# Attention over 32 batch rows on one core: two PSUM banks that change roles each half step, ScalarE's program written out, the low half of x formed by GpSimd

## The chip, the cores and the metric

The kernel runs on one core of a Trainium2 chip. The core has TensorE (matrix products into PSUM), VectorE, ScalarE, GpSimd (which here works on tiles in SBUF alone) and SyncE, which issues most DMAs. Each engine has its own instruction queue, in order, and they meet through semaphores. The metric is the device time of one execution in microseconds, lower is better.

## The reference, cut to what matters

The input x is 32 x 256 x 128. The first part is causal attention within each of the 32 batch rows (16 heads of 64, rotary turns of q and k), between two layer norms and with a residual. The second part is a transformer block (attention over the batch dimension and a mixture of experts), which the change leaves as it is.

```
def _L0_attn_ref(x, W_in, b_in, W_out, b_out):
    proj = x @ W_in.T + b_in
    ...
    q = _rope(q, sin, cos)
    k = _rope(k, sin, cos)
    att = jnp.einsum('bhqd,bhkd->bhqk', q, k) * jnp.asarray(scale, x.dtype)
    ...
    att = jax.nn.softmax(att, axis=-1)
    y = jnp.einsum('bhqk,bhkd->bhqd', att, v)
    return y @ W_out.T + b_out

x = x + _layernorm(_L0_attn_ref(_layernorm(x, axis=-1), ...), axis=-1)
x = x + _layernorm(_L0_ffn_ref(_layernorm(x, axis=-1), ...), axis=-1)
```

## The kernel before, in words

The first part (`attention_part`) works through the batch rows one after another, in a pipeline over several rows. A step(b) of every engine's program covers batch row b and has four turns of the loop over s; each has two places, 2s and 2s + 1, so eight places ("half steps") in all. A unit is a pair of heads; there are eight units in a batch row.

At place n of step(b) TensorE issues **projection n** of batch row b + 1 (`project_qk`, line 617): six matmuls, three terms for each of two blocks of 128 features, since x and the weights are split into a high half rounded to fp32r and a low half. Even n is q, odd n is k. All projections go to the bank `qk_p`. VectorE turns each (`turn`, line 500, two instructions per projection: bias, then times cosine and sine), SyncE swaps the halves by DMA, GpSimd adds both (`add_turned`, line 312). Because there is one bank, projection n waits for turn n - 1 (semaphore `turned`).

Behind projection n stands the **side job** of place n, from the list `SIDE_JOB = ["v2", "v3", "out0", None, "out1", "xT", "v0", "v1"]`. All of them go to the bank `side_p`. v0 to v3 are quarters of the value projection (line 643), emptied by ScalarE (`copy_values`, line 373). out0 and out1 are the two halves of the output projection of batch row b - 1 (line 626), emptied by VectorE, which adds the bias (`add_bias`, line 526, semaphore `out_step`). xT is the transpose of the normalised x of batch row b + 2 (line 636): ScalarE copies its high half (line 416) and VectorE forms the low half as the difference (`low_half_x`, line 488, semaphore `x_lo`). A side job waits until the side job before it has been emptied (`wait_side_free`).

Around these TensorE has the transposes of the probabilities (`turn_probs`, line 668, copied by ScalarE at line 380), the scores of two units (line 657), whose maxima VectorE takes (line 511) before ScalarE's exponentials (line 393), and the product with the values (line 680, copied by ScalarE at line 386). GpSimd weighs the probabilities with the reciprocal of their sums (lines 319 and 322, behind VectorE's line 519). `transposes n` below are those that stand ahead of projection n.

The order of VectorE's queue matters here. In turn s it is: maxima of two units, (in s = 3 the low half of x), reciprocal, turn 2s, then for s = 0 the end of batch row b - 2, for s = 1 `normalise_end` (line 482, two instructions, which normalise x of batch row b + 2) and after it `add_bias` of out0, for s = 2 `add_bias` of out1, for s = 3 the statistics of the output; then turn 2s + 1 and the other reciprocal.

VectorE's program is written out for all 32 batch rows. The others have the first and last rows written out and a loop over pairs of rows in between (`steps`), in which a wait on a count needs a register.

Of the kernel before, what the change touches and what calls it, by code (L numbers as in the profile page):

```python
# [45 lines left out]
HI, LO = 0, 1  # L46
# [46 lines left out]
def attention_part(nc, x, w_qkv, w_out, bias_qk, bias_v, bias_out, turns, identity, masks, x1, second):  # L93
# [5 lines left out]
    with ctx:  # L99
        def sb(name, shape, dt=F32):  # L100
            return ctx.enter_context(nc.sbuf_tensor(name, shape, dt))
# [27 lines left out]
        rstd_in = sb("rstd_in", [128, TILES])  # L129
        x_norm = sb("x_norm", [128, TILES, D])  # L130
        x_hl = [sb(f"x_hl{i}", [D, 2, COLS], F32R) for i in range(2)]
        turned_ab = [sb(f"turned_ab{i}", [128, 2, 2, COLS]) for i in range(4)]
# [41 lines left out]
        xT_ready = sem("xT_ready")  # L174
        x_hi = sem("x_hi")
        x_lo = sem("x_lo")
        qk_ready = sem("qk_ready")
# [25 lines left out]

        def first_row(row):
            return row.static and row.number() == 0

        def projection_bank(row, n):

            return turned_p[:, 0:512] if first_row(row) and n % 2 else qk_p[:, :]

# [9 lines left out]

        def wait_side_free(pe, b, place):

            n, at = place, b
            while True:
                n -= 1
                if n < 0:
                    n, at = n + PAIRS, at + -1
                job = SIDE_JOB[n]
                if job and side_row(job, at).exists():
                    row = side_row(job, at)  # L230
                    if job[0] == "v":
                        return wait(pe, v_copied, row.count(4, int(job[1]) + 1))
                    if job[0] == "o":
                        return wait(pe, out_step, row.count(6, int(job[3]) + 1))
                    return wait(pe, x_lo, row.count(1, 1))
                if at.static and at.number() < -3:
                    return
# [66 lines left out]
        def _(pool):  # L304
            def add_turned(row, n):
# [39 lines left out]
        def _(act):  # L345
# [21 lines left out]
            def copy_values(row, job):  # L367

                half, t = divmod(int(job[1]), 2)
                act.wait_ge(v_ready, row.count(4, int(job[1]) + 1))  # L370

                wait(act, heads_ready, (row + -2).count(PAIRS, PAIRS))
                act.activation(v_sb[row.parity][:, t, half * 512:half * 512 + 512], side_p[:, :],
                               ACT.Copy).then_inc(v_copied, 1)
# [25 lines left out]
            def step(b):  # L400
# [5 lines left out]
                def empty_side(place):  # L406
                    job = SIDE_JOB[place]
                    if not job or not side_row(job, b).exists():
                        return
                    if job[0] == "v":  # L410
                        copy_values(side_row(job, b), job)
                    if job[0] == "x":
                        act.wait_ge(xT_ready, new.count(1, 1))

                        wait(act, v_ready, (new + -1).count(4, 0))
                        act.activation(x_hl[new.parity][:, HI, :], side_p[:, 0:COLS], ACT.Copy).then_inc(x_hi, 1)

# [27 lines left out]

            steps(act, step)

        @block.vector
        def _(dve):
# [35 lines left out]

            def low_half_x(row):
                dve.wait_ge(x_hi, row.count(1, 1))
                dve.tensor_tensor(x_hl[row.parity][:, LO, :], side_p[:, 0:COLS],
                                  x_hl[row.parity][:, HI, :].bitcast(F32), ALU.subtract).then_inc(x_lo, 1)

            def turn(row, n):
# [5 lines left out]
                for c in range(2):  # L497
                    col = side * PAIRS + 2 * j + c
                    part = projection_bank(row, n)[:, c * COLS:(c + 1) * COLS].unsqueeze(1).to_broadcast([128, 2, COLS])
                    last = dve.scalar_tensor_tensor(out=turned_ab[n % 4][:, :, c, :], in0=part, scalar=bqk_sb[:, col:col + 1],  # L500
# [50 lines left out]
            def step(b):  # L551
# [7 lines left out]
                for s in range(STEPS):  # L559
                    row, u = unit(b, 2 * s, 2)  # L560
                    if row.exists():
                        maxima(row, u)
                        maxima(row, u + 1)
                    if s == 3 and new.exists():
                        low_half_x(new)
                    if row.exists():
# [26 lines left out]
        def _(pe):  # L593
# [14 lines left out]
            def project_qk(row, n):  # L608

                j, side = divmod(n, 2)  # L610
                bank = projection_bank(row, n)
                wait(pe, turned, row.count(8, n - 1 if first_row(row) else n))
                pe.wait_ge(x_lo, row.count(1, 1))
# [16 lines left out]
            def side_job(job, row):  # L630
                if job[0] == "o":
                    out_product(row, int(job[3]), range(PAIRS)).then_inc(out_ready, 1)
                elif job[0] == "x":
                    pe.wait_ge(ln_step, row.count(3, 3))
                    for t in range(TILES):
                        last = pe.transpose(side_p[:, 128 * t:128 * t + 128], x_norm[:, t, :], ident[:, :])
                    last.then_inc(xT_ready, 1)
                else:
                    pe.wait_ge(x_lo, row.count(1, 1))
                    half, t = divmod(int(job[1]), 2)  # L640
                    at = 2 * FEATS + 512 * half
                    for i, (of_w, of_x) in enumerate(TERMS):
                        last = pe.matmul(side_p[:, :], x_hl[row.parity][:, of_x, 128 * t:128 * t + 128], w_hl[:, of_w, at:at + 512],
                                         start=i == 0, stop=i == 2)
# [39 lines left out]
            def step(b):  # L684
                nxt = b + 1

                def side(place):
                    job = SIDE_JOB[place]
                    if job and side_row(job, b).exists() and not (job[0] == "o" and is_last(side_row(job, b))):
                        if job == "v0" and b.static and b.number() == -1:  # L690
                            pe.wait_ge(w_lo_values, 1)
                        wait_side_free(pe, b, place)
                        side_job(job, side_row(job, b))

                for s in range(STEPS):
# [28 lines left out]
                    if ending:  # L724
                        pe.wait_ge(turned, b.count(8, 8))
                        out_product(b, 1, range(0, 5))
# [726 lines left out]
```

## Time and profile before

| | us |
|---|---|
| median of 3 runs | 1720.48 (1719.2 to 1723.41) |
| the profiled execution | 1721.88 |
| its span, first to last instruction | 1720.1 |
| TensorE busy | 1617.3 (94%) |
| VectorE busy | 1434.8 (83%) |
| ScalarE busy | 1196.7 (70%) |
| GpSimd busy | 918.9 (53%) |

The first part takes the first six tenths of the span or so, the second part the rest. The profile has a page of groups of instructions, and its trace can be asked for a timeline of an engine (start, length, instruction, and what ended the idle time before it) and for the sum of what each engine waited for. Two things about reading it: a line of the timeline merges neighbouring instructions of one kind (x6 are six matmuls), and their starts are more exact than their ends, since instructions overlap on an engine.

### The profile page before, as it was taken

The numbers are of one execution on the slowest core, as the hardware profiler recorded it, in microseconds if no ns is written. First come the engines' busy times: TensorE is split into PE (matmuls) and PEld (weight loads), VectorE is DVE, ScalarE is ACT, GpSimd is POOL, SyncE is SP. The second block draws the span as 40 slices with busy tenths as digits, with TensorE's granted clock in tenths as the row PEclk, the third lists the DMA queues.
The fourth block names the chain that finished last, engine by engine and source line by source line (L and its number), as shares of the span: only waits on it lengthen the run. The fifth ranks groups of instructions, "written<-read, shape, count | busy, mean of one in ns | idle before, by whom it ended". The sixth has DMA issues, their size and how long they took to land. (4 is left out here: it accounts for less than half of the span.)

```text
span 1720.1 us, 47298 instructions
## 1 busy us (share of the span) xinstructions
PE 1617.3 (94%) x14562; PEld 1368.7 (80%) x14578; DVE 1434.8 (83%) x4945; ACT 1196.7 (70%) x3419; POOL 918.9 (53%) x1209
## 2 busy tenths in 40 slices
PE   6999999999999999999999994799999999999997
PEld 4788888888888888888888873688888888888886
DVE  6888889888888888898898866788888888888884
ACT  4788787787787887877877872456666665666652
POOL 4777676767777676767777662233233333223222
PEclk9999999999999999999999997899999999999998
DMA  4433333333233333333332321000100000000000
GB/s 133 114 106 83 79 82 80 77 81 81 73 83 77 78 83 77 80 82 77 80 81 73 81 55 31 14 1 21 29 28 18 18 18 18 18 18 18 23 23 13
DMA packets 104503, 99.15 MB, mean 58 GB/s; under 512 B 20689, under 2 KB 70610, under 8 KB 104146
## 3 DMA queue, kind: packets, MB, share of 16 engines
q1 hardware_dynamic: 103970, 97.38, 22.0%
q8 instruction: 41, 0.67, 0.2%
q10 hardware_dynamic: 432, 0.60, 0.1%
q14 instruction: 60, 0.49, 0.1%
HBM read 22.41 MB, written 8.39 MB: 18 GB/s over the span
## 5 line engine op out<-in xcount | busy, mean ns | idle before, releaser
L393 ACT ACTIVATE probs<-scores,neg_max 128x256 f32<-128x256 f32 (+1 forms) x1024 | 422.7, 429 | 74.2 <-DVE neg_max L511 71.4
L500 DVE SCALAR_TENSOR_TENSOR turned_ab<-qk_p,bqk_sb,turn_sb 128x512 f32<-128x512 f32 x504 | 354.5, 745 | 69.6 <-PE qk_p L617 67.8
L511 DVE CUSTOM_DVE_ANT_0 scores<-scores,mask_sb 128x256 f32<-128x256 f32 (+1 forms) x1024 | 328.8, 394 | 48.6 <-PE scores L657 48.5
L312 POOL TENSOR_TENSOR qk<-turned_ab,swapped_b 128x512 f32<-128x512 f32 x256 | 328.4, 1283 | 18.4 <-DMA swapped_b<-turned_ab 18.1
L319 POOL TENSOR_TENSOR probs<-probs,inv 128x256 f32<-128x256 f32 x256 | 157.3, 614 | 290.7 <-DVE inv L519 290.6
L380 ACT ACTIVATE probs_T<-turned_p 128x768 f32<-128x768 f32 x256 | 208.1, 813 | 95.6 <-PE turned_p L668 88.8
L1294 PEld LDWEIGHTS down<-w_sb,mid 128*128 128x128 f32 x2048 | 246.9, 192 | 30.4 <-DVE acc L1137 14.6
L1294 PE MATMUL down<-w_sb,mid 128*128 128x128 f32 x2048 | 252.9, 277 | 9.0 <-DVE acc L1137 6.5
L617 PE MATMUL qk_p<-x_hl,w_hl 128*128 128x256 f32 x1512 | 245.2, 298 | 10.6 <-DVE turned_ab L500 4.3
L322 POOL TENSOR_SCALAR probs<-probs,inv 128x256 f32<-128x256 f32 x512 | 240.0, 482 | 0.0
L1027 ACT ACTIVATE mid<-up 128x512 f32<-128x512 f32 x256 | 147.8, 607 | 122.2 <-PE up L1285 117.8
L617 PEld LDWEIGHTS qk_p<-x_hl,w_hl 128*128 128x128 f32 x1512 | 194.8, 189 | 44.6 <-issue 21.5
L668 PE MATMUL turned_p<-ident,probs 128*128 128x128 f32 x1536 | 211.2, 274 | 12.0 <-issue 9.5
L393 ACT ACTIVATION_READ_ACCUMULATOR probs<-scores,neg_max 128x1 f32 x1024 | 218.8, 214 | 0.0
L1137 DVE SCALAR_TENSOR_TENSOR acc<-down,gates,acc 128x128 f32<-128x128 f32 x512 | 142.9, 342 | 81.4 <-PE down L1294 79.8
L668 PEld LDWEIGHTS turned_p<-ident,probs 128*128 128x128 f32 x1536 | 176.1, 140 | 42.0 <-issue 24.6
L657 PE MATMUL scores<-qk 64*128 64x256 f32 (+1 forms) x2048 | 203.4, 338 | 1.5 <-POOL qk L312 1.5
L657 PEld LDWEIGHTS scores<-qk 64*128 64x128 f32 x2048 | 167.2, 188 | 34.9 <-issue 10.9
L680 PE MATMUL turned_p<-probs_T,v_sb 128*64 128x256 f32 (+1 forms) x2048 | 194.9, 332 | 0.0
L680 PEld LDWEIGHTS turned_p<-probs_T,v_sb 128*64 128x64 f32 x2048 | 126.7, 136 | 52.6 <-ACT probs_T L380 0.2
L511 DVE DVE_READ_ACCUMULATOR2_ANT neg_max<- 128x1 f32 x1024 | 145.4, 142 | 0.0
L1281 PE MATMUL up<-hn_hl,w_hl 128*128 128x512 f32 x256 | 116.6, 455 | 7.6 <-ACT mid L1027 7.6
(130 smaller groups left out, 2524.2 us busy)
## 6 DMA issues: line engine op xcount, KB each, us to landing
swapped_b<-turned_ab SPq DMA_DIRECT2D x1024, 64.0 KB, 2.0
x_in<-in_x SPq DMA_DIRECT2D x32, 128.0 KB, 2.2
x_res<-in_x SPq DMA_DIRECT2D x32, 128.0 KB, 2.2
x<-x_new SPq DMA_DIRECT2D x32, 128.0 KB, 1.9
xb<-x SPq DMA_DIRECT2D x16, 256.0 KB, 2.8
xr<-x SPq DMA_DIRECT2D x16, 256.0 KB, 2.9
out<-fin SPq DMA_DIRECT2D x64, 64.0 KB, 1.7
w_sb<-in_w SPq DMA_DIRECT2D x2, 1024.0 KB, 5.2
```

Source lines behind the costliest of these rows:

```text
L312: pool.tensor_tensor(qk[row.parity][:, side, 2 * j:2 * j + 2, :], turned_ab[n % 4][:, 0, :, :], swapped_b[n % 4][:, :, :], ALU.add).then_i ...
L319: pool.tensor_tensor(p[:, :, COLS:KEYS], p[:, :, COLS:KEYS], i[:, 1, :].unsqueeze(2).to_broadcast([128, 2, 128]), ALU.mult)
L322: last = pool.tensor_scalar(p[:, h, 0:COLS], p[:, h, 0:COLS], i[:, 0, h:h + 1], 1.0, ALU.mult, ALU.mult)
L380: act.activation(probs_T[u % 2][:, :], turned_p[:, 0:2 * KEYS], ACT.Copy).then_inc(probsT_copied, 1)
L393: last = act.activation(probs[u % 4][:, h, at:at + keys], scores[u % 2][:, h, at:at + keys], ACT.Exp, scale=-1.0, bias=neg_max[u % 4][:, t ...
L500: last = dve.scalar_tensor_tensor(out=turned_ab[n % 4][:, :, c, :], in0=part, scalar=bqk_sb[:, col:col + 1], in1=turn_sb[:, side, :, :], o ...
L511: last = dve.tensor_tensor_reduce(s, s, mask_sb[:, COLS - keys:COLS], -1.0, 3.0e38, ALU.add, ALU.min, neg_max[u % 4][:, t, h:h + 1])
L617: last = pe.matmul(bank[:, c * COLS:(c + 1) * COLS], w_hl[:, of_w, at:at + 128], x_hl[row.parity][:, of_x, :], start=c == 0 and i == 0, st ...
L657: last = pe.matmul(scores[u % 2][:, h, at:at + keys], q[of, first:first + 128], k[of, 0:keys], start=True, stop=True)
L668: last = pe.transpose(turned_p[:, h * KEYS + to:h * KEYS + to + 128], probs[u % 4][:, h, of:of + 128], ident[:, :])
L680: last = pe.matmul(heads_p[u % 2][64 * h:64 * h + 64, first:COLS], v[:, t, f:f + HEAD_DIM], p[:, at:at + COLS - first], start=t == 0, stop ...
L1294: last = pe.matmul(down[e % 2][:, t * D:(t + 1) * D], mid[e % 2][:, half, 128 * t:128 * t + 128], w2_sb[:, e, half, :], start=half == 0, s ...
```

## The change

- Two banks change roles. Projection n goes to `qk_p` for even n and to `side_p` for odd n; the side job of place n goes to the other bank. So projection n + 1 uses the bank of side job n, and side job n that of projection n - 1. `wait_bank_free` walks back through the places to what used the bank last and waits for its emptying. In the places with a job before them a projection now waits for that job's emptying, and a side job for the turn of the projection before.
- ScalarE copies the whole transpose of x to a new tile `x_T`, behind the copy of the high half, and GpSimd forms the low half from `x_T` (between its weighing and its rotation sum of the last s); VectorE's instruction for it is gone. The bank is free when `x_T` is copied.
- The value jobs wait for the low half only ahead of the term that uses it (v0), the sum of the biases has no wait for the turns.
- ScalarE's program is written out for all batch rows.

```diff
+        def projection_bank(n):
+            return side_p if n % 2 else qk_p
...
+        def job_bank(job):
+
+            return qk_p if SIDE_JOB.index(job) % 2 else side_p
+
+        def wait_bank_free(pe, b, projects, place):
+
+            n, at, projection = place, b, projects
             while True:
-                n -= 1
+                n, projection = n - 1, not projection
                 if n < 0:
                     n, at = n + PAIRS, at + -1
                 job = SIDE_JOB[n]
-                if job and side_row(job, at).exists():
+                if projection and (at + 1).exists():
+                    return wait(pe, turned, (at + 1).count(8, n + 1))
+                if not projection and job and side_row(job, at).exists():
                     row = side_row(job, at)
                     if job[0] == "v":
                         return wait(pe, v_copied, row.count(4, int(job[1]) + 1))
                     if job[0] == "o":
                         return wait(pe, out_step, row.count(6, int(job[3]) + 1))
-                    return wait(pe, x_lo, row.count(1, 1))
+                    return wait(pe, x_copied, row.count(1, 1))
...
+            def low_half_x(row):
+
+                pool.wait_ge(x_hi, row.count(1, 1))
+                pool.wait_ge(x_copied, row.count(1, 1))
+                pool.tensor_tensor(x_hl[row.parity][:, LO, :], x_T[:, :], x_hl[row.parity][:, HI, :].bitcast(F32),
+                                   ALU.subtract).then_inc(x_lo, 1)
...
+                        if s == 3 and ahead == 1 and (b + 2).exists():
+                            low_half_x(b + 2)
...
+                        act.activation(x_hl[new.parity][:, HI, :], job_bank(job)[:, 0:COLS], ACT.Copy).then_inc(x_hi, 1)
+                        wait(act, x_lo, new.count(1, 0))
+                        act.activation(x_T[:, :], job_bank(job)[:, 0:COLS], ACT.Copy).then_inc(x_copied, 1)
...
-            steps(act, step)
+            for number in range(-2, ROWS + 2):
+                step(Row(0, number))
...
-            def low_half_x(row):
-                dve.wait_ge(x_hi, row.count(1, 1))
-                dve.tensor_tensor(x_hl[row.parity][:, LO, :], side_p[:, 0:COLS],
-                                  x_hl[row.parity][:, HI, :].bitcast(F32), ALU.subtract).then_inc(x_lo, 1)
...
-                pe.wait_ge(turned, PAIRS)
...
-                wait(pe, turned, row.count(8, n - 1 if first_row(row) else n))
+                wait_bank_free(pe, row + -1, True, n)
                 pe.wait_ge(x_lo, row.count(1, 1))
...
-                    pe.wait_ge(x_lo, row.count(1, 1))
+                    pe.wait_ge(x_hi, row.count(1, 1))
...
+                        if job == "v0" and of_x == LO:
+                            pe.wait_ge(x_lo, row.count(1, 1))
```

TensorE before, places 2 and 3 of a batch row: projection 2, side job out0, the transposes, projection 3, the transposes of place 4.

```order
L617 MATMUL qk_p<-x_hl,w_hl 128x256 [waits x_lo,turned]
L617 MATMUL qk_p<-x_hl,w_hl 128x256 x5
L626 MATMUL side_p<-wout_sb,heads_T 128x128 [waits heads_done,v_copied]
L626 MATMUL side_p<-wout_sb,heads_T 128x128 x7
L668 MATMUL turned_p<-ident,probs 128x128 [waits heads_done,probsT_copied,weighed]
L668 MATMUL turned_p<-ident,probs 128x128 x5
L617 MATMUL qk_p<-x_hl,w_hl 128x256 [waits x_lo,turned]
L617 MATMUL qk_p<-x_hl,w_hl 128x256 x5
L668 MATMUL turned_p<-ident,probs 128x128 [waits heads_done,probsT_copied,weighed]
L668 MATMUL turned_p<-ident,probs 128x128 x5
```

TensorE after, the same places.

```order
L632 MATMUL qk_p<-x_hl,w_hl 128x256 [waits x_lo,v_copied]
L632 MATMUL qk_p<-x_hl,w_hl 128x256 x5
L641 MATMUL side_p<-wout_sb,heads_T 128x128 [waits heads_done,turned]
L641 MATMUL side_p<-wout_sb,heads_T 128x128 x7
L685 MATMUL turned_p<-ident,probs 128x128 [waits heads_done,probsT_copied,weighed]
L685 MATMUL turned_p<-ident,probs 128x128 x5
L632 MATMUL side_p<-x_hl,w_hl 128x256 [waits x_lo,out_step]
L632 MATMUL side_p<-x_hl,w_hl 128x256 x5
L685 MATMUL turned_p<-ident,probs 128x128 [waits heads_done,probsT_copied,weighed]
L685 MATMUL turned_p<-ident,probs 128x128 x5
```

The second L617 row with a wait (projection 3) had `qk_p` and waited for `turned`, the turn of projection 2. As L632 it has `side_p` and waits for `out_step`, VectorE's bias add of out0. Side job out0 waited for the value copies of the side job before and now waits for a turn. The order of the instructions is as before.

GpSimd before, around the last s of a batch row: weighing (L319, L322), rotation sum (L312).

```order
L319 TENSOR_TENSOR probs<-probs,inv 128x2x128 [waits inv_done]
L322 TENSOR_SCALAR probs<-probs,inv 128x256 x2
L312 TENSOR_TENSOR qk<-turned_ab,swapped_b 128x512 [waits scores_ready,turned,swapped0]
L319 TENSOR_TENSOR probs<-probs,inv 128x2x128 [waits inv_done]
L322 TENSOR_SCALAR probs<-probs,inv 128x256 x2
L312 TENSOR_TENSOR qk<-turned_ab,swapped_b 128x512 [waits scores_ready,turned,swapped1]
```

GpSimd after, the same stretch.

```order
L337 TENSOR_TENSOR probs<-probs,inv 128x2x128 [waits inv_done]
L340 TENSOR_SCALAR probs<-probs,inv 128x256 x2
L330 TENSOR_TENSOR x_hl<-x_T,x_hl 128x256 [waits x_copied,x_hi]
L323 TENSOR_TENSOR qk<-turned_ab,swapped_b 128x512 [waits scores_ready,turned,swapped0]
L337 TENSOR_TENSOR probs<-probs,inv 128x2x128 [waits inv_done]
L340 TENSOR_SCALAR probs<-probs,inv 128x256 x2
L323 TENSOR_TENSOR qk<-turned_ab,swapped_b 128x512 [waits scores_ready,turned,swapped1]
```

The low half of x (L330) has come in between a weighing and a rotation sum. It waits for both of ScalarE's copies of x.

## Rows read from the trace of the kernel before

**Rows 1.** By stretch: length, busy us (instructions) by engine, clock, DMA share, GB/s.

```profile
600.00:800.00 200.00, 197.36 (x1716) 165.16 (x1713) 175.36 (x664) 160.70 (x566) 140.79 (x204) 1.00 0.32 80
```

**Rows 2.** Waits from 300 to 900 us: sum, times, longest.

```profile
PEld qk_p L617 <- DVE turned_ab L500: 7.3, 19, 0.4
...
PEld side_p L643 <- DVE x_hl L488: 3.9, 19, 0.2
```

**Rows 3.** Timeline of TensorE: start, length, what, instructions merged, idle before.

```profile
602.51 0.97 PE L617 MATMUL qk_p<-x_hl,w_hl 128*128 128x256 f32 x6
...
603.32 0.86 PE L643 MATMUL side_p<-w_hl,x_hl 128*128 128x512 f32 x3
...
604.99 0.97 PE L617 MATMUL qk_p<-x_hl,w_hl 128*128 128x256 f32 x6
...
613.37 0.94 PE L617 MATMUL qk_p<-x_hl,w_hl 128*128 128x256 f32 x6
...
614.56 0.85 PE L668 MATMUL turned_p<-ident,probs 128*128 128x128 f32 x6 [0.25 <-issue]
...
621.47 0.96 PE L617 MATMUL qk_p<-x_hl,w_hl 128*128 128x256 f32 x6
...
626.40 0.98 PE L617 MATMUL qk_p<-x_hl,w_hl 128*128 128x256 f32 x6
...
627.38 0.96 PE L643 MATMUL side_p<-w_hl,x_hl 128*128 128x512 f32 x3
...
628.88 0.97 PE L617 MATMUL qk_p<-x_hl,w_hl 128*128 128x256 f32 x6
...
634.09 0.99 PE L617 MATMUL qk_p<-x_hl,w_hl 128*128 128x256 f32 x6
```

**Rows 4.** Timeline of VectorE, same batch row.

```profile
603.52 1.41 DVE L500 SCALAR_TENSOR_TENSOR turned_ab<-qk_p,bqk_sb,turn_sb 128x512 f32<-128x512 f32 x2 [0.29 <-PE qk_p L617]
...
611.48 1.41 DVE L500 SCALAR_TENSOR_TENSOR turned_ab<-qk_p,bqk_sb,turn_sb 128x512 f32<-128x512 f32 x2
...
612.81 1.68 DVE L482 TENSOR_SCALAR x_norm<-x_in,mv_in,rstd_in 128x128 f32<-128x128 f32 x2
...
614.41 0.28 DVE L526 TENSOR_TENSOR att<-side_p,ball_sb 128x128 f32<-128x128 f32 x1
...
621.10 0.29 DVE L526 TENSOR_TENSOR att<-side_p,ball_sb 128x128 f32<-128x128 f32 x1 [0.37 <-PE side_p L626]
...
626.90 0.42 DVE L488 TENSOR_TENSOR x_hl<-side_p,x_hl 128x256 fp32r<-128x256 f32 x1
```

**Rows 5.** Timeline of GpSimd, same batch row.

```profile
613.12 1.28 POOL L312 TENSOR_TENSOR qk<-turned_ab,swapped_b 128x512 f32<-128x512 f32 x1
...
625.54 1.27 POOL L312 TENSOR_TENSOR qk<-turned_ab,swapped_b 128x512 f32<-128x512 f32 x1
...
627.48 0.61 POOL L319 TENSOR_TENSOR probs<-probs,inv 128x256 f32<-128x256 f32 x1 [0.68 <-DVE inv L519]
```

**Rows 6.** Timeline of ScalarE, same batch row.

```profile
604.30 0.60 ACT L373 ACTIVATE v_sb<-side_p 128x512 f32<-128x512 f32 x1
...
613.65 0.81 ACT L380 ACTIVATE probs_T<-turned_p 128x768 f32<-128x768 f32 x1 [0.96 <-PE turned_p L668]
...
623.25 0.39 ACT L416 ACTIVATE x_hl<-side_p 128x256 fp32r<-128x256 f32 x1
...
625.19 0.47 ACT L393 ACTIVATE probs<-scores,neg_max 128x256 f32<-128x256 f32 x1 [0.83 <-DVE neg_max L511]
...
628.38 0.60 ACT L373 ACTIVATE v_sb<-side_p 128x512 f32<-128x512 f32 x1
```

**Rows 7.** Line 482 from 60 to 1000 us: count, ns min/median/max, first and last start.

```profile
L482 DVE TENSOR_SCALAR x_norm<-x_in,mv_in,rstd_in x58: 337/867/1341, 75.6 to 960.5; 128x128 f32<-128x128 f32 x58
```

**Rows 8.** Timeline of VectorE at the start of the program.

```profile
16.18 0.59 DVE L482 TENSOR_SCALAR x_norm<-x_in,mv_in,rstd_in 128x128 f32<-128x128 f32 x2
```

**Rows 9.** Timeline of TensorE at the end of the prologue.

```profile
28.81 1.91 PE L601 MATMUL turned_p<-wout_sb,bv_sb 128*1 128x128 f32 x16 [0.65 <-DVE turned_ab L500]
```

More of the change, by code:

```diff
@@ L130, in attention_part @@
         x_norm = sb("x_norm", [128, TILES, D])
+        x_T = sb("x_T", [D, COLS])
         x_hl = [sb(f"x_hl{i}", [D, 2, COLS], F32R) for i in range(2)]
@@ L175, in attention_part @@
         x_hi = sem("x_hi")
+        x_copied = sem("x_copied")
         x_lo = sem("x_lo")
@@ L202, in unit, with is_last, out_bank @@
             return b + (u + ahead) // PAIRS, (u + ahead) % PAIRS
[L204 to L209, printed above, removed]
+        def is_last(row):
+            return row.static and row.number() == ROWS - 1
+        def out_bank(row, t):
+            return qk_p if is_last(row) and t == 1 else side_p
+        def projection_bank(n):
+            return side_p if n % 2 else qk_p
         def side_row(job, b):
@@ L219, in out_bank @@
             return qk_p if is_last(row) and t == 1 else side_p
-        def wait_side_free(pe, b, place):
-            n, at = place, b
+        def job_bank(job):
+            return qk_p if SIDE_JOB.index(job) % 2 else side_p
+        def wait_bank_free(pe, b, projects, place):
+            n, at, projection = place, b, projects
             while True:
-                n -= 1
+                n, projection = n - 1, not projection
                 if n < 0:
@@ L372, in copy_values @@
                 wait(act, heads_ready, (row + -2).count(PAIRS, PAIRS))
-                act.activation(v_sb[row.parity][:, t, half * 512:half * 512 + 512], side_p[:, :],
+                act.activation(v_sb[row.parity][:, t, half * 512:half * 512 + 512], job_bank(job)[:, :],
                                ACT.Copy).then_inc(v_copied, 1)
@@ L415, in empty_side @@
                         wait(act, v_ready, (new + -1).count(4, 0))
-                        act.activation(x_hl[new.parity][:, HI, :], side_p[:, 0:COLS], ACT.Copy).then_inc(x_hi, 1)
+                        act.activation(x_hl[new.parity][:, HI, :], job_bank(job)[:, 0:COLS], ACT.Copy).then_inc(x_hi, 1)
+                        wait(act, x_lo, new.count(1, 0))
+                        act.activation(x_T[:, :], job_bank(job)[:, 0:COLS], ACT.Copy).then_inc(x_copied, 1)
                 for s in range(STEPS):
@@ L498, in turn @@
                     col = side * PAIRS + 2 * j + c
-                    part = projection_bank(row, n)[:, c * COLS:(c + 1) * COLS].unsqueeze(1).to_broadcast([128, 2, COLS])
+                    part = projection_bank(n)[:, c * COLS:(c + 1) * COLS].unsqueeze(1).to_broadcast([128, 2, COLS])
                     last = dve.scalar_tensor_tensor(out=turned_ab[n % 4][:, :, c, :], in0=part, scalar=bqk_sb[:, col:col + 1],
@@ L563, in step @@
                         maxima(row, u + 1)
-                    if s == 3 and new.exists():
-                        low_half_x(new)
                     if row.exists():
@@ L610, in project_qk @@
                 j, side = divmod(n, 2)
-                bank = projection_bank(row, n)
-                wait(pe, turned, row.count(8, n - 1 if first_row(row) else n))
+                bank = projection_bank(n)
+                wait_bank_free(pe, row + -1, True, n)
                 pe.wait_ge(x_lo, row.count(1, 1))
@@ L635, in side_job @@
                     for t in range(TILES):
-                        last = pe.transpose(side_p[:, 128 * t:128 * t + 128], x_norm[:, t, :], ident[:, :])
+                        last = pe.transpose(job_bank(job)[:, 128 * t:128 * t + 128], x_norm[:, t, :], ident[:, :])
                     last.then_inc(xT_ready, 1)
                 else:
-                    pe.wait_ge(x_lo, row.count(1, 1))
+                    pe.wait_ge(x_hi, row.count(1, 1))
                     half, t = divmod(int(job[1]), 2)
@@ L642, in side_job @@
                     for i, (of_w, of_x) in enumerate(TERMS):
-                        last = pe.matmul(side_p[:, :], x_hl[row.parity][:, of_x, 128 * t:128 * t + 128], w_hl[:, of_w, at:at + 512],
+                        if job == "v0" and of_x == LO:
+                            pe.wait_ge(x_lo, row.count(1, 1))
+                        last = pe.matmul(job_bank(job)[:, :], x_hl[row.parity][:, of_x, 128 * t:128 * t + 128], w_hl[:, of_w, at:at + 512],
                                          start=i == 0, stop=i == 2)
@@ L691, in side @@
                             pe.wait_ge(w_lo_values, 1)
-                        wait_side_free(pe, b, place)
+                        wait_bank_free(pe, b, False, place)
                         side_job(job, side_row(job, b))
@@ L724, in step @@
                     if ending:
-                        pe.wait_ge(turned, b.count(8, 8))
+                        pe.wait_ge(v_copied, b.count(4, 4))
                         out_product(b, 1, range(0, 5))
```

## The prediction

> **What bounds the kernel now.** The change touches the first part alone (attention over 32 batch rows), so I read that part, first by stretches of time. In a window from its middle [rows 1] TensorE is busy 197.4 of 200 us at full clock, VectorE 175.4, ScalarE 160.7, GpSimd 140.8. TensorE is the engine that has hardly a gap, so the next view is who waits for whom [rows 2]: over 19 rows of the batch (300 to 900 us) TensorE's weight loads for a projection waited 7.3 us for VectorE's turns, those of the values 3.9 us for VectorE's low half of x. That is 0.6 us of a batch row, so there is little to win. The length of a batch row is read from TensorE's timeline: projection 0 starts at 602.51 and again at 634.09 [rows 3], 31.58 us apart.
>
> The third view is one batch row instruction by instruction, on all engines [rows 3 to 6]. It has four steps of two half steps; I call them half steps 0 to 7, by the number n of the projection. Two things matter there. Half step 1: projection 1 (604.99) starts 0.06 after the end of turn 0 (603.52 + 1.41 = 604.93), so a consumer's end plus 0.06 is the price of a release. Half step 3: VectorE does turn 2 (611.48), then both normalisations of x (612.81, 1.68 for the two), then the bias add of side job out0 (614.41, 0.28) [rows 4], while TensorE has long gone on: its projection 3 started at 613.37 and waited for turn 2 alone.
>
> **The change, part by part.** *1. Odd projections move into the side bank.* Projection n+1 now stands behind whoever empties side job n, and side job n behind turn n-1; projection n+1 no longer waits for turn n. All eight places of a batch row:
> - Projection 3 is behind out0's bias add. In VectorE's order that add stands behind turn 2 and both normalisations. It ends at 614.41 + 0.28 = 614.69, so projection 3 can start at 614.75, where it started at 613.37: 1.38 later. A part of this was idle anyway: the transposes of half step 4 began at 614.56, 1.19 behind projection 3, because ScalarE's copy of the transposes before ended at 613.65 + 0.81 = 614.46 [rows 3, 6]. That copy doesn't depend on projection 3 and is done by then, so the distance shrinks to the 0.81 that a projection takes until the next block (602.51 to 603.32). The transposes start at 614.75 + 0.81 = 615.56, 1.00 late. Behind them in TensorE's queue stand the scores of two units, the weighing of values and projection 4; VectorE waits for the scores, and turn 3 itself, which began right behind the add, must now wait for projection 3 until 614.75 + 0.94 = 615.69, 1.0 late. Nothing later in the batch row gives it back, as TensorE runs without a gap through half steps 4 to 6.
> - Can VectorE be earlier at the bias add? It goes without a pause from turn 0 at 603.52, which waits for projection 0, to the add: 11.2 us. So the start of projection 3 hangs on projection 0 by a chain through VectorE, and an earlier projection 1 or 2 doesn't help. The new batch row is 614.75 - 602.51 = 12.24, and from there 634.09 - 613.37 - 0.38 = 20.34, together 32.58 against 31.58.
> - Projection 5 is behind out1's add, which ends at 621.10 + 0.29 = 621.39; plus 0.06 is 621.45, and it starts at 621.47 now. Nothing, with 0 to 0.1 as ends. This place shows what half step 3 would be without the normalisations.
> - Projection 1 was held by turn 0 until 604.99; now ScalarE's copy of v2 holds it, which ends at 604.30 + 0.60 = 604.90. One wait takes the other's place, and it isn't on the chain through VectorE.
> - Projection 7 was held by turn 6 until 628.88; now it is the copy of v0, which ended at 628.38 + 0.60 = 628.98. v0 itself no longer waits for the low half of x in its bank, so it starts at 626.40 + 0.81 = 627.21 and not 627.38, and its copy ends near 628.81: projection 7 at 628.83 to 628.87. I take -0.05; the ends are +0.15 (v0 gains nothing) and -0.13.
> - Projections 0, 2, 4 and 6 and the side jobs get waits for things that were over a half step or more before; the closest is side job v1 behind turn 6, which must be over before projection 7 already now: nothing.
>
> How often: the late bias add needs out0 and a normalisation in one batch row. The normalisations between 60 and 1000 us are 58, two in each of 29 batch rows [rows 7]. Neighbouring rows differ by a few hundredths in this distance, so I take 0.985: 29 x 0.985 = 28.6 us. Projection 7 gives 29 x -0.05 = -1.5.
>
> *2. Why the normalisations are so long.* The two take 1.68 us here and the same work took 0.59 at 16.18 us, when GpSimd's program hadn't reached its batch rows yet [rows 8]. GpSimd's rotation sum runs from 613.12 to 614.40 [rows 5], and the second normalisation ends right behind it. The median of 867 ns over all 58, with 1341 at most, says that this holds in nearly every row [rows 7]. GpSimd's order up to there is unchanged, and its sum hangs on the same reciprocal of VectorE as before, so I keep 1.68. With 0.59 instead, projection 3 would start at 613.66, inside the 0.38 that was idle anyway, and the 28.6 would be 0; that is rival A. The Trainium skill (SBUF — State Buffer, "Who interferes with whom") says that VectorE and GpSimd share a port pair as an exclusive lock, that tensor_scalar can need it, and that whichever starts first has it for its whole instruction while the other is blocked. By that rule, the trace agrees: this is a price of 1.1 us that a new consumer of the add pays each time, where a cost counted from the instruction alone would see none.
>
> *3. ScalarE copies x in full* (32 times). The copy of its high half is such an operation, at 623.25, 0.39 long. A second one pushes the next copy of transposes by 0.3 to 0.4; after that ScalarE idles 0.83 for VectorE's maxima (625.19) [rows 6], which covers it. Nothing, up to 0.4 each if the cover is gone.
>
> *4. The low half moves from VectorE to GpSimd.* VectorE loses 0.42 at 626.90, right ahead of a turn that needs projection 6, which isn't over before 626.40 + 0.98 = 627.38: no gain. GpSimd gets about 0.61 (its 128x256 sum at 627.48 took that) ahead of the rotation sum at 625.54 (1.27 long), which then ends at 627.42, before its next work at 627.48 [rows 5]. Hidden with nothing to spare; were it not, 0.0 to 0.3 a row on GpSimd, which idles before most of its weighings.
>
> *5. ScalarE's program written out.* VectorE's already is, and its 175.4 us of 200 show no waits of its own. ScalarE loses register instructions ahead of its waits. Where it matters (copies of v2 and v0) the copy starts 0.12 and 0.04 behind the end of the matmuls, so the gain is at most 0.1 a row; a loss from fetching more code has no row here, and the nearest, VectorE, shows none. I take 0, with 3 us either side.
>
> *6. The start.* The sum of the biases no longer waits for the last turn, which cost 0.65 [rows 9]. I take -0.5.
>
> Sum: 28.6 - 1.5 - 0.5 = 26.6. The profiled execution took 1721.88 (span 1720.10, 1.78 around it), so 1748.5 by it; the median of the runs before is 1720.48, 1.4 lower, so 1747.1. I say 1747.
>
> **Rivals.**
> *A, faster: the bias add comes early enough.* If VectorE's normalisations miss GpSimd's sum, they take 0.6 and projection 3 loses nothing. Then TensorE bounds again and keeps what the waits of [rows 2] give: about 0.1 at projection 1 and 0.05 at projection 7, 0.15 x 30 = 4.5, and the start's 0.5, perhaps 1 more. That is 1714 to 1716. For it: 0.6 us of waits a row are named. Against: both instructions hang on the same reciprocal on VectorE, so their distance doesn't drift. It decides from where the add ends by 613.98.
> *B, more: ScalarE becomes late.* It now stands ahead of TensorE at projections 1 and 7, and it got 0.3 us of work. If its copies come 0.15 to 0.3 late at two places, 30 x 0.3 to 0.6 is 9 to 18 us above the forecast: 1756 to 1765. Against: its idle time of 0.83 in each step.
> *C, the delay is made good.* TensorE's 1.00 at half step 4 would be paid by waits for VectorE later on, which go as VectorE gets ahead. But only 0.6 a row is there, and most of it at projection 1, before the stall. With all of it, 1720 + 29 x 0.4 = 1732; to come within 0.3% it would need more than the trace has: 1716 to 1725.
> *D, the change doesn't do what it says:* the order of instructions shows the new wait at projection 3, so this has no weight of its own.
>
> **How the numbers follow.** Forecast 0.76, A 0.11, B 0.08, C 0.05. The forecast's own range is 1740 to 1754: a stall of 0.85 to 1.1 a row, projection 7 and ScalarE at either end. The unknown ends (0 to 1.38 a row) lie outside of it. For 8 in 10 I go to 1737 below, to a C that is half made good, and to 1758 above, into B. This kernel's measurement can tell about 0.3% (5.2 us) from no change. Slower: forecast and B, 0.84; same: C, 0.05; faster: A, 0.11.
>
> **What would show it.** In the profile after, the projection into the side bank at half step 3 should be released by the bias add (VectorE att), with TensorE idle some 1.0 to 1.4 us before it, in 29 rows, 28 to 40 us in all; the batch row should be 32.5 us; VectorE's idle time before the turns should grow by about 1 us a row, and its busy time fall by some 13 us. The normalisations should still have a median near 870 ns. Projections 1 and 7 should be released by ScalarE's value copies, within 0.1 us of the old places. The prediction is wrong if no such wait stands ahead of projection 3, if the normalisations are short, or if ScalarE holds TensorE by more than 0.1 us at a place.

## The result, and the profile after

The changed kernel takes 1743.16 us (median of 4 runs, 1741.31 to 1747.79); the kernel before takes 1721.95 over the runs beside it. The ratio is 1.0127, 95% interval 1.0114 to 1.0141: 21 to 22 us slower. The forecast was 1747 with a range of 1737 to 1758.

The waits come first, over the 19 batch rows from 300 to 900 us, as in [rows 2] (engine, line, releaser: sum in us, times, longest).

```profile
PEld side_p L632 <- DVE att L544: 26.8, 19, 1.5
PE side_p L632 <- DVE att L544: 22.2, 19, 1.2
...
PEld side_p L632 <- ACT v_sb L393: 10.8, 36, 0.3
```

The two waits of [rows 2] are gone. A new one stands in their place: TensorE waits 22.2 / 19 = 1.17 us in each batch row for the bias add (`att`, now line 544). ScalarE's value copies hold the weight loads (PEld) of projections 1 and 7 by 0.3 each (10.8 / 36), where VectorE's turn held that of projection 1 by 7.3 / 19 = 0.38 before. By stretch, to be laid beside [rows 1]:

```profile
600.00:800.00 200.00, 192.13 (x1668) 161.70 (x1666) 168.06 (x630) 156.59 (x557) 140.49 (x203) 1.00 0.31 77
```

TensorE has gone from 197.36 to 192.13 busy us in 200, VectorE from 175.36 to 168.06: both idle more, and neither has become full. Next, TensorE's timeline over one batch row (against [rows 3]):

```profile
615.85 0.99 PE L632 MATMUL qk_p<-x_hl,w_hl 128*128 128x256 f32 x6
...
618.24 0.97 PE L632 MATMUL side_p<-x_hl,w_hl 128*128 128x256 f32 x6
...
628.05 0.97 PE L632 MATMUL side_p<-x_hl,w_hl 128*128 128x256 f32 x6 [1.17 <-DVE att L544]
628.86 0.82 PE L685 MATMUL turned_p<-ident,probs 128*128 128x128 f32 x6
...
648.29 0.96 PE L632 MATMUL qk_p<-x_hl,w_hl 128*128 128x256 f32 x6
```

From projection 0 to the next it is 648.29 - 615.85 = 32.44 us, where it was 31.58. Projection 3 starts 12.20 behind projection 0, and the transposes follow it after 0.81. VectorE at the same place (against [rows 4]):

```profile
626.14 1.66 DVE L505 TENSOR_SCALAR x_norm<-x_in,mv_in,rstd_in 128x128 f32<-128x128 f32 x2
627.72 0.28 DVE L544 TENSOR_TENSOR att<-side_p,ball_sb 128x128 f32<-128x128 f32 x1
629.06 1.41 DVE L518 SCALAR_TENSOR_TENSOR turned_ab<-side_p,bqk_sb,turn_sb 128x512 f32<-128x512 f32 x2 [1.07 <-PE side_p L632]
```

The add ends at 628.00, projection 3 starts 0.05 later, and turn 3 then waits 1.07 us for it. The normalisations are as long as in [rows 7] (now line 505):

```profile
L505 DVE TENSOR_SCALAR x_norm<-x_in,mv_in,rstd_in x58: 340/863/1323, 74.7 to 983.2; 128x128 f32<-128x128 f32 x58
```

Over the whole: the second part's first matmul came at 1052.72 us before and comes at 1076.46 now, 23.7 later. The other 2.2 us between the profiled executions (spans 1720.1 and 1746.0) lie in the second part, which nobody changed; the other three executions had spans of 1739.5 to 1741.5, so that looks like scatter of one execution.

### The profile page after: what moved, and what is told of

Its sections match the earlier page's. It is cut to its first block and busy times, and to the rows that moved or that the text cites. A ratio compares the mean times of both kernels' runs of the same rounds, so it can differ in the third digit from the quotient of the medians.

```text
span 1746.0 us, 46502 instructions
## 1 busy us (share of the span) xinstructions
PE 1617.6 (93%) x14562; PEld 1370.0 (78%) x14578; DVE 1427.0 (82%) x4913; ACT 1201.8 (69%) x3451; POOL 937.4 (54%) x1241
## 5 line engine op out<-in xcount | busy, mean ns | idle before, releaser
L518 DVE SCALAR_TENSOR_TENSOR turned_ab<-side_p,bqk_sb,turn_sb 128x512 f32<-128x512 f32 x256 | 180.2, 746 | 79.7 <-PE side_p L632 78.6
L518 DVE SCALAR_TENSOR_TENSOR turned_ab<-qk_p,bqk_sb,turn_sb 128x512 f32<-128x512 f32 x256 | 180.4, 746 | 29.1 <-PE qk_p L632 27.9
L632 PE MATMUL side_p<-x_hl,w_hl 128*128 128x256 f32 x768 | 125.8, 300 | 41.0 <-DVE att L544 33.8
L632 PEld LDWEIGHTS side_p<-x_hl,w_hl 128*128 128x128 f32 x768 | 100.3, 192 | 63.3 <-DVE att L544 40.7
```

What stands on the lines that cost most here:

```text
L632: last = pe.matmul(bank[:, c * COLS:(c + 1) * COLS], w_hl[:, of_w, at:at + 128], x_hl[row.parity][:, of_x, :], start=c == 0 and i == 0, st ...
```

## The experiments

The theory after the result: the whole loss is the bias add behind the two normalisations, which are long because GpSimd's rotation sum holds the second. The main rival: roles that change each half step are slower by themselves. A table of all runs first, with the length of a batch row as read from the timelines between 300 and 700 us (two numbers: odd and even rows differ). Each ratio is to the executions of the kernel before made beside that run, whose medians lie between 1722.0 and 1723.9 us.

| kernel | time, us | ratio to before, interval | batch row, us |
|---|---|---|---|
| before | 1722.5 | | 31.58 |
| changed | 1743.2 | 1.0127, 1.0114 to 1.0141 | 32.43 |
| changed, bias add first | 1717.7 | 0.9971, 0.9962 to 0.9981 | 31.42 |
| before, bias add first | 1722.9 | 1.0003, 0.9995 to 1.0012 | 31.57 |
| changed, short sum | 1717.2 | 0.9968, 0.9951 to 0.9986 | 31.46 |
| changed, low half on VectorE | 1775.3 | 1.0301, 1.0284 to 1.0318 | 33.37 |
| changed, x copied twice | 1745.6 | 1.0125, 1.0109 to 1.0142 | 32.45 |
| before, ScalarE written out | 1720.6 | 0.9993, 0.9984 to 1.0002 | 31.57 |
| before, x on GpSimd, written out | 1720.9 | 0.9988, 0.9978 to 0.9998 | 31.57 |
| before, x on GpSimd, loop | 1742.6 | 1.0113, 1.0096 to 1.013 | 31.58, 33.26 |
| changed, loop | 1768.7 | 1.0269, 1.0254 to 1.0284 | 32.50, 34.11 |
| before, one more copy | 1723.8 | 1.0, 0.9991 to 1.001 | 31.58 |
| before, two more copies | 1740.2 | 1.0102, 1.0085 to 1.0119 | 31.58, 33.18 |

### The bias add ahead of the normalisations, in either kernel

```diff
-                    if s == 1 and new.exists():
-                        normalise_end(new)
                     if s in (1, 2) and prev.exists():
                         add_bias(prev, s - 1)
+                    if s == 1 and new.exists():
+                        normalise_end(new)
```

For the changed kernel:

> The changed kernel, but VectorE adds the bias of out0 ahead of the two normalisations of x, not behind them. Theory (the stall is the bias add standing behind the normalisations): the add then ends about 0.3 us behind turn 2, which is when projection 3 could start anyway; the wait of TensorE for VectorE at projection 3 goes from about 1.2 us a batch row to under 0.1, the batch row falls from 32.43 to 31.4 to 31.5 us, and the time to 1714 to 1719, a little below the kernel before. Rival (two banks with alternating roles are slower by themselves, since each projection stands behind a side job's emptying): the batch row stays above 32 us and the time above 1735.

For the kernel before:

> The kernel before with the same swap on VectorE (bias add of out0 ahead of the normalisations). Theory: no projection waits for that add in the kernel before, so the time stays within 0.15% of it (1719 to 1724). Rival (the swap is good by itself, whatever the banks do): 5 us or more faster.

Measured: 1717.7 us and a batch row of 31.42 for the first, 1722.9 and 31.57 for the second. VectorE's timeline of the first:

```profile
609.01 1.41 DVE L518 SCALAR_TENSOR_TENSOR turned_ab<-qk_p,bqk_sb,turn_sb 128x512 f32<-128x512 f32 x2
610.55 0.29 DVE L544 TENSOR_TENSOR att<-side_p,ball_sb 128x128 f32<-128x128 f32 x1
610.76 1.51 DVE L505 TENSOR_SCALAR x_norm<-x_in,mv_in,rstd_in 128x128 f32<-128x128 f32 x2
```

and TensorE's:

```profile
610.28 0.82 PE L685 MATMUL turned_p<-ident,probs 128*128 128x128 f32 x6
610.90 0.97 PE L632 MATMUL side_p<-x_hl,w_hl 128*128 128x256 f32 x6
```

The add now ends at 610.84 and projection 3 starts at 610.90, 0.62 behind the transposes, where 0.57 is the least seen. The normalisations are nearly as long as ever (1.51), but nothing waits for them. Something has changed within the pair: the first now starts inside GpSimd's sum and takes 0.90 to 1.42 us in the 29 rows, and the second takes 0.33 to 0.34; in the changed kernel the first took 0.34 to 0.43 and the second 1.30 to 1.32. Long is the one that meets the sum. So the new roles with this order are 25 us faster than the changed kernel and 0.3% faster than the kernel before; the same swap does nothing where no projection waits for the add. The rival (the roles by themselves are slower) is refuted: with the stall away they gain 0.16 us a batch row, 0.09 each at projections 1 and 7.

### GpSimd's rotation sum cut short beside the normalisations

```diff
-                pool.tensor_tensor(qk[row.parity][:, side, 2 * j:2 * j + 2, :], turned_ab[n % 4][:, 0, :, :],
-                                   swapped_b[n % 4][:, :, :], ALU.add).then_inc(rotated, 1)
+                cut = 4 if n == 1 and not (row.static and row.number() < 2) else COLS
+                pool.tensor_tensor(qk[row.parity][:, side, 2 * j:2 * j + 2, 0:cut], turned_ab[n % 4][:, 0, :, 0:cut],
+                                   swapped_b[n % 4][:, :, 0:cut], ALU.add).then_inc(rotated, 1)
```

> The changed kernel, but GpSimd's rotation sum for projection 1 (the one that runs beside the two normalisations) covers 4 of 256 columns from batch row 2 on; the rest of those keys stays what it was, so the output isn't the reference's. Theory (the second normalisation is held until GpSimd's sum ends, and the bias add and projection 3 behind it): the normalisations' median falls from 863 ns to 350 to 550, TensorE's wait at projection 3 from 1.2 to 0.1 to 0.4 us, time 1716 to 1725. Rival (the normalisations are as long by themselves, or are held by something else): their median stays above 800 ns and the time within 3 us of the changed kernel.

Measured: 1717.2 us. GpSimd's sum took 0.20 us, and line 506 (the normalisations), count and ns min/median/max, is this:

```profile
L506 DVE TENSOR_SCALAR x_norm<-x_in,mv_in,rstd_in x58: 333/340/427, 74.8 to 956.9; 128x128 f32<-128x128 f32 x58
```

Against 340/863/1323 in the changed kernel: nothing on VectorE was touched, and the longest fell from 1323 to 427 ns with the work of another engine. (The medians fall too, but read them with care: half of the 58 are first normalisations, half second ones, and 863 is the middle between the longest first, 429, and the shortest second, 1297.) So the long normalisation was a wait for GpSimd inside the instruction. It doesn't show as a wait anywhere: VectorE counts as busy. The Trainium skill (SBUF — State Buffer, "Who interferes with whom") calls it an exclusive lock on a shared port pair, held for the whole instruction by whichever engine came first. By that rule the second normalisation is held by a sum that began before it, and the trace of the kernel before agrees: in all 29 rows the sum began 0.02 to 0.06 us ahead of it, and it ended 0.08 behind the sum. "For the whole instruction" is nearly right here: the 0.34 that a free normalisation takes doesn't fit into 0.08, so the hold ended some 0.26 before the sum's recorded end (an estimate from these numbers; the ends on GpSimd are rough). TensorE's wait at projection 3 fell from 22.2 / 19 = 1.17 to 3.7 / 19 = 0.19 for the matmuls, and from 26.8 / 19 = 1.41 to 8.2 / 19 = 0.43 for their weight loads:

```profile
PEld side_p L633 <- DVE att L545: 8.2, 19, 0.6
...
PE side_p L633 <- DVE att L545: 3.7, 19, 0.4
```

That is no more than the 1.19 - 0.81 = 0.38 that was idle behind projection 3 before, for ScalarE's copy of transposes [rows 3], so it costs next to nothing: batch row 31.46.

### The low half of x back on VectorE, banks as changed

```diff
-                    return wait(pe, x_copied, row.count(1, 1))
+                    return wait(pe, x_lo, row.count(1, 1))
...
+                    if s == 3 and new.exists():
+                        low_half_x(new)
```

(`low_half_x` reads `qk_p`; ScalarE's full copy and GpSimd's part are out.)

> The changed kernel with alternating banks, but VectorE forms the low half of x from the bank as in the kernel before; no full copy of x, nothing new on GpSimd; ScalarE's program written out. Projection 6 stands in the bank of that transpose, so it now waits for VectorE, whose low half comes behind the maxima of the last step, 0.5 us after projection 6 could start and 0.4 long. Theory: about 0.9 to 1.0 us more a batch row than the changed kernel, a wait of TensorE for VectorE's x_hl ahead of projection 6, time 1766 to 1774. Rival (such a wait is absorbed, and the one at projection 3 was special): within 5 us of the changed kernel.

Measured: 1775.3 us, a little over what I gave, with a batch row of 33.37, 0.94 above the changed kernel. The waits:

```profile
PE side_p L635 <- DVE att L545: 21.0, 18, 1.2
...
PE qk_p L635 <- DVE x_hl L507: 16.3, 18, 0.9
```

A second stall of the same kind stands beside the first: 16.3 / 18 = 0.91 a row, and it counts in full, beside an unchanged 21.0 / 18 = 1.17 for the bias add. This is what the full copy of x by ScalarE is for: it frees the bank in time for projection 6. So projection 3 is no special place: a bank whose emptying comes late in VectorE's order stalls projection 6 too.

### One more copy of x on ScalarE

```diff
+                        act.activation(x_T2[:, :], job_bank(job)[:, 0:COLS], ACT.Copy)
                         act.activation(x_T[:, :], job_bank(job)[:, 0:COLS], ACT.Copy).then_inc(x_copied, 1)
```

> The changed kernel with one more copy of x by ScalarE in each batch row, into a tile that nothing reads (0.27 us until the next start, ahead of the full copy). ScalarE idles 0.57 us for VectorE's maxima right behind the copy of transposes that follows. Theory (ScalarE's copy of x is covered): batch row 32.43 to 32.48 us, time within 3 us of the changed kernel (1741 to 1746). Rival (ScalarE's added work is a part of the loss): 0.27 us a batch row, 8 to 9 us more, 1751 or more, with TensorE waiting for ScalarE behind the scores of the last step.

Measured: 1745.6 us, ratio 1.0125 against 1.0127 of the changed kernel, batch row 32.45. ScalarE's timeline behind the copies:

```profile
606.55 0.41 ACT L440 ACTIVATE x_T<-qk_p 128x256 f32<-128x256 f32 x1
606.82 0.85 ACT L401 ACTIVATE probs_T<-turned_p 128x768 f32<-128x768 f32 x1
...
607.96 0.47 ACT L414 ACTIVATE probs<-scores,neg_max 128x256 f32<-128x256 f32 x1 [0.29 <-DVE neg_max L531]
```

The idle time in front of the exponential was 0.83 in [rows 6], 0.57 to 0.58 in the changed kernel, and is 0.29 here: each copy takes 0.27 of it and passes nothing on. With projections 1 and 7 no later than before, rival B of the prediction (ScalarE becomes late) is refuted in the written out form.

### ScalarE's program, written out or a loop

Two runs change the form alone (`steps(act, step)` against a Python loop over all batch rows). The kernel before, written out:

> The kernel before with ScalarE's program written out for all batch rows, nothing else. Theory: 0, within 3 us of the kernel before. Rival (more code to fetch costs time on ScalarE): 5 us or more slower, with idle time of ScalarE that nothing releases. Other rival (the loop's registers cost time): 5 us or more faster.

The changed kernel, as a loop:

> The changed kernel with ScalarE's program as a loop again, all else as changed. Theory: within 3 us of the changed kernel (1740 to 1747), and the batch row within 0.1 us of 32.43. Rival (written out ScalarE is a part of the loss): 5 us or more faster than the changed kernel; or, if the written out form hid a loss of the loop, 5 us or more slower, since ScalarE's copies now stand ahead of projections 1 and 7.

The first gave 1720.6 us, no change that can be measured. The second gave 1768.7 us, 25 us above the changed kernel: my theory of 0 is wrong there, and by far; the expectation names this outcome among its rivals, but for another reason. Its waits, the ones that the changed kernel lacks:

```profile
ACT probs_T L400 <- issue: 21.0, 9, 2.6
PEld turned_p L696 <- ACT probs_T L400: 16.8, 9, 2.1
```

and ScalarE's timeline at one of the nine places:

```profile
623.12 0.60 ACT L393 ACTIVATE v_sb<-qk_p 128x512 f32<-128x512 f32 x1
625.91 0.81 ACT L400 ACTIVATE probs_T<-turned_p 128x768 f32<-128x768 f32 x1 [2.19 <-issue]
```

Once in two batch rows, at the first instruction of an iteration, ScalarE stands still for 2.2 us and no engine has released it. The queue of instruction transfers shows more traffic. Before, the changed kernel, and the changed kernel with the loop:

```profile
q14 instruction: 60, 0.49, 0.1%
```

```profile
q14 instruction: 83, 0.68, 0.1%
```

```profile
q14 instruction: 120, 0.98, 0.2%
```

From 300 to 900 us the kernel before has 20 packets, which I put down to VectorE's written out program. The changed kernel has 38 there, and with the loop 63: 43 more than before for nine iterations, some 4.8 each. The reading is that the longer loop is loaded anew each time around; the queue doesn't name the engine it loads for, but the idle time at each iteration start comes and goes with the packets in every run.

Is it the banks that bring this about, or the x copy in the loop's body? The kernel before with x copied by ScalarE and formed on GpSimd, written out and as a loop (the edits are those of the change for `low_half_x` and `x_T`, with `side_p` as the bank):

> The kernel before with parts 3 to 5 of the change and not the banks: ScalarE copies x in full, GpSimd forms its low half, ScalarE's program is written out; projections stay in one bank and side jobs in the other. Theory: v0's wait for VectorE's low half (0.2 us a batch row) goes, turn 6 can begin a little earlier, nothing else: 1716 to 1722. Rival (GpSimd or ScalarE gets too late by the moved work): 1725 or more.

> As the run before in this list (x copied by ScalarE, low half on GpSimd, banks as before), but with ScalarE's program as a loop. New theory, from the run of the changed kernel with the loop (1768.7 us, 2.2 us of ScalarE idle at each start of an iteration, 120 packets on the instruction queue against 60): the few instructions that the x copy adds to ScalarE's loop make it be fetched again in each iteration; then this kernel loses some 20 to 27 us too (1740 to 1747) and has some 120 packets on that queue. Rival (the alternating banks expose ScalarE's iteration start, which was hidden before): within 3 us of the run without the loop, and packets near 60.

Measured: 1720.9 and 1742.6 us, 83 and 120 packets. The banks are not needed for it. The written out one also shows that parts 3 to 5 of the change together, without the banks, move the time by 0.1% at most: v0's wait is gone and TensorE's wait for turns has risen in its stead, from 7.3 in [rows 2] to

```profile
PEld qk_p L629 <- DVE turned_ab L514: 14.9, 38, 0.4
```

How near was the kernel before to that point? One copy more in each iteration, then one in each batch row, into a tile that nothing reads:

```diff
+                        if new.parity == 0:
+                            act.activation(x_T2[:, :], side_p[:, 0:COLS], ACT.Copy)
                         act.activation(x_hl[new.parity][:, HI, :], side_p[:, 0:COLS], ACT.Copy).then_inc(x_hi, 1)
```

> The kernel before, ScalarE's program as a loop, with one more copy of x in every second batch row, into a tile that nothing reads: one instruction more in the loop's body, where the runs of 1742.6 and 1768.7 us had some three more. It asks how near the kernel before stands to the point from which its loop is fetched anew. If it is over the point: idle time of 1.5 to 2.6 us of ScalarE with no releaser in each iteration, 110 to 125 packets on the instruction queue, 1738 to 1746. If not: 60 packets and within 3 us of the kernel before (1719 to 1726). I expect the second, with 0.6.

> The kernel before with ScalarE's loop and one more copy of x in every batch row, two instructions more in the loop's body than before (one more cost nothing: 1723.8 us and 60 packets on the instruction queue; the two kernels that were fetched anew had three more with what they wait for). Question: on which side of the point are two? Fetched anew: 110 to 125 packets, 1738 to 1746 us, batch rows of 31.6 and 33.2 us in turn. Not: 60 packets, 1720 to 1726 us. I give both 0.5. Either way ScalarE's work in the batch rows themselves (0.27 us) is covered and costs nothing.

Measured: 1723.8 us with one, 1740.2 us with two (60 and 120 packets). The first of the two kernels loses nothing that can be measured, the second 17 us, and the work itself is the same 0.27 us a batch row that was free in the run above.

## Why the prediction came out right, point by point, and where it missed

- **Projection 3 behind the bias add.** Right in place, releaser and number: 29 batch rows, wait 1.17 us (33.8 in all, 28 to 40 said), and the normalisations' median stayed at 863 ns. Size: the batch row was to grow by 0.985 - 0.05 = 0.93 and grew by 0.85. Projection 3 came 12.20 behind projection 0 (12.24 said), the rest of the row took 20.24 (20.29 said), and 32.43 is the mean over many rows. 29 x 0.85 = 24.7.
- **The start.** -0.5 was said; the projection ahead of the first out0 came at 72.40 where it had come at 73.29, so -0.9. 24.7 - 0.9 = 23.8 against the 23.7 of the profiled executions' first part. So the sum of 26.6 was 2.9 us too much, in three terms: the stall was 0.85 + 0.09 = 0.94 a row and not 0.985 (29 rows, 1.3 us), projection 7 gave 0.09 a row and not 0.05 (1.2), the start 0.4 more than said.
- **Against the clock.** The medians differ by 21.2, with scatter of some 2 us on either side; and the runs before, taken again, have a median of 1721.95 and later 1722.5 to 1723.9 where I had 1720.48. The forecast of 1747 is 3.8 us above the measured 1743.2, and would be 5.4 above it from the median of 1721.95.
- **Projections 1 and 7.** They start 2.39 and 2.40 behind projections 0 and 6, 2.48 before. Within the 0.1 that was said, released by ScalarE's copies, as said. Of the signs of being wrong, "if ScalarE holds TensorE by more than 0.1 us at a place" was set too tight: the waits show 0.3 us for the weight loads at both places, and yet both projections start earlier than before, since one wait has taken the other's place.
- **The lock, rival A's hinge.** Held in all 29 rows. The prediction reached this by a reading that doesn't carry it: a median of 867 over 58 is the middle between two groups (first ones up to 433 ns, second ones from 1301) and no instruction took it; that all second ones are long has to be read one by one. The short sum shows what rival A would have been: 1717.2, where 1714 to 1716 was worked out from 1720.48 (by its ratio of 0.9968, that is 1715.0).
- **The low half on GpSimd.** It took 0.73, not 0.61; I had read the length from another sum. The rotation sum behind it ran on into the next weighing's time, and nobody waited.
- **The missed step: parts 3 and 5 as two edits at nothing each.** "I take 0, with 3 us either side" for the written out program, and nothing for the full copy as long as ScalarE's idle time covers it. Both hold in the form that the change has: the two together cost nothing (1720.9), and a further copy in the written out program is covered (1745.6). Each by itself is another matter. The copy with ScalarE's loop kept, with the low half on GpSimd, costs 20 us (1742.6), and a bare copy into an unread tile 17 (1740.2), though ScalarE's idle time covers the work; writing the program out is worth nothing in the kernel before (1720.6) and 25 us in the changed kernel. The term of 0 came out because the two cancel, which the prediction didn't foresee: that part was luck. I had looked for a loss in the long form and not for one in the loop.
- **VectorE's busy time** was to fall by 13 us and fell by 7.8 (1434.8 to 1427.0). The low half's 0.42 overlaps its neighbours, so that 32 times 0.34 from start to start, 10.9, is what could go; of the rest, turn 3 stands alone behind a gap in 29 rows and counts in full. The first half is borne out by the pair without the banks: 1434.7 written out and 1425.2 with x on GpSimd, 9.5 less. The second is argued and not measured. VectorE's idle time before its turns was to grow by about 1 us a row; it grew from 39.3 to 62.8 over the 19 rows, 1.2 a row.

## What to carry to other kernels

When a consumer is moved from one buffer to another, ask not only when the buffer's last user can finish but what stands ahead of that user in its engine's queue: the bias add takes 0.28 us and cost 0.85 us a batch row, and one swap of two independent pieces in VectorE's order turned a loss of 1.3% into a gain of 0.3%. Look for that swap before giving up on the buffers. And two edits that are free together may not be free one at a time: the copy was free only beside the written out program. Count a loop's code as something that has a size.

## What the runs showed of the hardware

- **A loop on ScalarE stalls at each iteration once its code has grown past a point.** With one instruction more in its body than in the kernel before: 60 packets on the instruction queue, 1723.8 us. With two more: 120 packets, ScalarE idle for 20.1 us at 9 iteration starts from 300 to 900 us (up to 2.4 each), batch rows of 31.58 and about 33.2 in turn, 1740.2 us. Without the instructions that only wait for a semaphore these bodies have 186 instructions (before), 187 and 188; with them 256, 257 and 258. A written out program was transferred too (83 packets) and showed no such idle time, so the transfer alone doesn't cost; that the jump back does is the likely reading, not a separate measurement. Nor is it settled what the point is: the rows written out ahead of the loop grew as well (370, 373 and 376 instructions), so the loop's place in the program moved together with its length, and no run holds one of them fixed. The last body without the stall has just one instruction more than that of the kernel before, which I had not expected.
- **Hidden waits inside an instruction.** VectorE's 128x128 tensor_scalar took some 340 ns with GpSimd's sum out of the way and 1297 to 1341 ns when the sum had just begun (the second normalisation, before and changed); the profile books the difference as busy time.
- **Scatter.** Executions of one kernel differ by up to 8 us (1713.9 to 1721.7 with the short sum), while the batch rows of one trace mostly agree within 0.05, so the batch row says more about small costs (32.43 against 32.45 with one copy more) than the times do.
